# Score products of the pair behind the latent unit, issued at the end of their step

## The diff under test

In the step of the second pair (`FIRST[1]`, behind the latent unit) TensorE issues the score products behind the transposes, the tail and the projection of that step; the score products of other steps stay where they were. VectorE reads the pieces of the projection that are its own (0, 1 and 3) one step later, in the middle of the step.

```diff
@@ -598,15 +598,14 @@
                     pe.wait_ge(m["lg_sb"], NS)
                     pe.wait_ge(m["gk_done"], 1)
 
-                    def step(it, k):
+                    def scores(k):
                         s_ = k // NU
-
                         if k < NT * UN:
                             t, u = unit(k)
                             i, b = t % SUP, s_ % 2
                             if k % NU == 0:
-                                pe.wait_ge(m["proj_a"], at(it, 2 * len(PA), len(PA) * s_ + (pa_before(FV) if k else len(PA))))
-                                pe.wait_ge(m["proj_d"], at(it, 2 * (NPC - len(PA)), (NPC - len(PA)) * (s_ + 1)))
+                                pe.wait_ge(m["proj_a"], len(PA) * s_ + (pa_before(FV) if k else len(PA)))
+                                pe.wait_ge(m["proj_d"], (NPC - len(PA)) * (s_ + 1))
                                 if s_:
                                     pe.wait_ge(m["prev_k"], s_)
                                 else:
@@ -631,6 +630,13 @@
                                                              kt[32 * j:32 * j + 32, b, g2, c0:c0 + P], start=True, stop=True)
                                 last_.then_inc(m["s_ps"], 2)
 
+
+                    def step(it, k):
+                        s_ = k // NU
+
+                        if k % UN != FIRST[1]:
+                            scores(k)
+
                         n = k - LT
                         if 0 <= n < NT * UN:
                             pe.wait_ge(m["p_sc"], n + 1)
@@ -677,6 +683,9 @@
                                 if part == 0 and p == NPC - 1:
                                     last_.then_inc(m["half"], 1)
                             last_.then_inc(m["proj_ps"], 1)
+
+                        if k % UN == FIRST[1]:
+                            scores(k)
 
                         n = k - LP
                         if 0 <= n < NT * UN and n % UN not in FIRST:
@@ -935,6 +944,10 @@
                                     if c % 2:
                                         ins.then_inc(m["s_rd"], 1)
 
+                        ps, p, part = piece(k - 1)
+                        if p is not None and p not in PA and part == KD - 1:
+                            take_piece(it, ps, p, bank[5])
+
                         if k % NU == 0 and 0 < s_ < NS:
                             gates(None, s_)
 
@@ -956,9 +969,6 @@
                         if k != 5:
                             routing(k)
 
-                        ps, p, part = piece(k)
-                        if p is not None and p not in PA and part == KD - 1:
-                            take_piece(it, ps, p, bank[5])
 
                     steps(v, step)
 
```

## What the kernel has to compute

```python
sc = jnp.einsum('bhnid,bhnjd->bhnij', Qb, Kw) / np.sqrt(D)      # local: 64 queries x 128 keys a block
p = jax.nn.softmax(jnp.where(mask[None, None], sc, -jnp.inf), axis=-1)
local = jnp.einsum('bhnij,bhnjd->bhnid', p, Vw)
lsc = jnp.einsum('bhsd,bhnd->bhsn', GQ, GK) / np.sqrt(LAT_HD)   # latent: 64 pooled keys
lp = jax.nn.softmax(jnp.where(lmask[None, None], lsc, -jnp.inf), axis=-1)
rem = jnp.einsum('bhsn,bhnd->bhsd', lp, GV)                     # then @ r_out_w, by heads
out = gl * local + gr * rem                                     # gates: sigmoids of Q
return out @ w_out
```

## The kernel as it stood

| | |
|---|---|
| time, median of 3 | 1120.43 us (1120.16 to 1120.48) |
| the profiled execution: time, span | 1122.89 us, 1121.2 us |
| TensorE busy | 1031.6 us, 92% |
| VectorE busy | 594.5 us, 53% |
| ScalarE busy | 538.3 us, 48% |
| GpSimd busy | 458.8 us, 41% |

### Profiler output for the unedited kernel

The page is one execution under the profiler, slowest core; times in us unless marked ns, Lnnn a source line. Parts: engine busy times, 40 slices in busy tenths (PEclk is TensorE's granted clock), DMA queues, the critical chain, the costliest instruction groups (busy, mean ns, idle before and its releaser), DMA issues. The chain is left out here.

```text
span 1121.2 us, 27795 instructions
## 1 busy us (share of the span) xinstructions
PE 1031.6 (92%) x9640; PEld 856.2 (76%) x9641; DVE 594.5 (53%) x2167; ACT 538.3 (48%) x1735; POOL 458.8 (41%) x409
## 2 busy tenths in 40 slices
PE   5977898988989888689999999999998999999998
PEld 5855666666666665478888888888887888888887
DVE  7667767667676768623333333333332444544444
ACT  2245988989888888622222222222222223332332
POOL 8532987455444547743427071643601111001110
PEclk9988999999999999989999999999998999999999
DMA  8291433101010012143031313404001110111110
GB/s 282 75 329 48 129 120 97 24 9 31 9 24 17 16 23 96 37 150 141 28 140 44 125 41 127 140 28 140 28 15 43 57 58 26 40 47 56 56 38 19
DMA packets 53613, 82.77 MB, mean 74 GB/s; under 512 B 6032, under 2 KB 43024, under 8 KB 53264
## 3 DMA queue, kind: packets, MB, share of 16 engines
q1 hardware_dynamic: 39696, 43.80, 12.5%
q0 software_dynamic: 9600, 33.56, 8.5%
q10 hardware_dynamic: 4224, 4.19, 1.1%
HBM read 48.51 MB, written 26.74 MB: 67 GB/s over the span
## 5 line engine op out<-in xcount | busy, mean ns | idle before, releaser
L1207 PE MATMUL bank<-weights,fxh 128*128 x608 | 168.2, 399 | 1.3 <-DVE fxl L1259 1.2
L1363 PE MATMUL bank<-exh,weights 128*128 128x512 f32 x512 | 160.2, 394 | 2.8 <-PEq L1095 2.8
L1345 POOL DMA_INDIRECT gat<-yg_rows,slot x32 | 30.3, 948 | 245.6 <-DVE acc L1425 204.3
L1207 PEld LDWEIGHTS bank<-weights,fxh 128*128 128x128 f32 x608 | 112.5, 190 | 23.3 <-issue 1.8
L933 DVE CUSTOM_DVE_ANT_0 wraw<-bank,mask 128x128 f32<-128x128 f32 x512 | 117.6, 286 | 21.1 <-PE bank L630 20.5
L1264 DVE TENSOR_TENSOR hs<-sl,bank 128x512 f32<-128x512 f32 x76 | 52.3, 688 | 137.1 <-ACT sl L1131 137.0
L432 POOL TENSOR_TENSOR wraw<-wraw,fs 128x512 f32<-128x512 f32 (+1 forms) x80 | 80.0, 1000 | 92.7 <-DVE fs L955 74.8
L1131 ACT ACTIVATE sl<-bank 128x512 f32<-128x512 f32 x76 | 45.5, 599 | 146.9 <-PE bank L1207 146.9
L1226 PE MATMUL bank<-weights,hth 128*128 x608 | 113.6, 288 | 2.2 <-DVE htl L1271 2.2
L1363 PEld LDWEIGHTS bank<-exh,weights 128*128 128x128 f32 x512 | 97.0, 191 | 23.1 <-issue 3.0
L432 POOL TENSOR_TENSOR prob<-prob,fs 128x512 f32<-128x512 f32 (+1 forms) x80 | 80.0, 1001 | 75.7 <-DVE fs L955 61.5
(11 more groups left out here) (235 smaller groups left out, 2335.7 us busy)
## 6 DMA issues: line engine op xcount, KB each, us to landing
st<-in_w_t POOLq DMA_DIRECT2D x21, 1024.0 KB, 7.7
vs<-v SPq DMA_DIRECT2D x64, 96.0 KB, 2.2
xg_rows<-zrow SPq DMA_DIRECT2D x1, 4864.0 KB, 17.2
xin<-xg_rows SPq DMA_DIRECT2D x38, 128.0 KB, 2.0
yg_rows<-ysb SPq DMA_DIRECT2D x38, 128.0 KB, 1.7
acc<-in_x SPq DMA_DIRECT2D x8, 512.0 KB, 5.2
xn_rows<-xn_t ACTq DMA_DIRECT2D x8, 512.0 KB, 3.3
xn_cols<-xnt SPq DMA_DIRECT2D x1, 4096.0 KB, 11.9
```

Source lines behind the costliest of these rows:

```text
L1207: last_ = T.matmul(bank[2 * q + ab][:], st_[:, k, :], wt[:, bass.ds(par, 1), k, ab, 512 * q:512 * q + 512].rearrange("p o f -> p (o f)"), ...
L1363: last_ = T.matmul(bank[2 * (c % 2) + ab][:], wt[:, B0, k, ab, P * c:P * c + P], xs[:, k, :], start=(n == 0), stop=(n == 3 * KD - 1))
```

## On the chip

Slower: a run takes 3.2% more time than it did.

The kernel became slower: 1153.85 us (1149.47 to 1160.84, 4 runs) against 1120.3 us before (1116.03 to 1120.48, 4 runs); the ratio is 1.0315, with a 95% interval of 1.0256 to 1.0374. The profiled execution took 1155.47 us, its span is 1153.7 us.

A forecast was written before the change was run, and what follows sets the result against it. ScalarE was taken to bound most of an attention tile. A loss of 14 us in projection tiles and up to 4 us in the others, less up to 6 us from later reads, made 12 us: 1132 us, range 1116 to 1143 us.

The forecast's parts named there:

- Slower, since all that stands ahead of the scores delays them: Second pair's step, behind the latent unit: with a projection, scores start 1.27 us later, exponentials about 1.0 us; slower, chance 0.72.
- VectorE's later reads give back up to 6 us: End of step: VectorE no longer waits for a projection; 21 reads at an estimated 0.3 us give back up to 6 us.
- In the other 18 tiles 0.74 us goes ahead, of which 0.5 us is filled, so 0.2 us each: Tiles without a projection in this step: only transposes and tail go ahead of the scores, costing up to 4 us.
- 14 tiles with a projection at 1.0 us: Tiles with a projection in this step, two of four in seven supertiles: exponentials about 1.0 us later each, 14 us.
- The strongest way to the other side: Attention tile bounded by TensorE's order: filled 0.5 us in 32 tiles, VectorE's 6 us; 1098 us, likelier 1109; faster, chance 0.2.
- The premise that ScalarE bounds the tile: Attention stage, tile of about 11.4 us: ScalarE bounds most of it, its exponentials running almost without a gap between latent units.

## Review

### Why the prediction got the direction, and a third of the size

**The main cause.** The kernel lost 33.5 us because the score products behind the latent unit start later, in every tile, and VectorE, which takes everything in order, then works later while TensorE has too little left to do. With the score products late and VectorE's reads of the projection left where they were the kernel took 1167.2 us; with these reads one step later and the scores left where they were ("the late reads alone") 1112.7 us, against 1119.4 us before. In the profiled executions TensorE was idle 22.5 us longer and busy 10.0 us longer with the same products, together the 32.5 us by which the span grew. In the attention, over the same tiles, its waits grew from 41.8 to 63.2 us, by 21.4 us, and its clock was at half in five stretches that the kernel before does not have, in length seven times 3.4 us; at an estimated 1.68 us each these are 11.8 us. The two make 33.2 us, with some 0.2 us of waiting in each stretch counted in both.

**"Slower, since all that stands ahead of the scores delays them": right.** In a step with a projection the scores were to start 1.27 us later and ScalarE's exponentials 1.0 us. In a tile with the same projection of 288 columns (18), counted from the latent maximum, they were 1.40 and 0.99 us later.

**"VectorE's later reads give back up to 6 us": right in size.** Alone they gave 6.7 us.

**"In the other 18 tiles 0.74 us goes ahead, of which 0.5 us is filled, so 0.2 us each": this term failed.** The half microsecond was read off one step, which has a projection, a wait of 1.21 us before the scores, and an early copy of bank 4 by ScalarE. In the kernel before, the tiles without a projection in that step had little or nothing to fill: their scores waited 0.43 us in tiles 19, 23 and 27 (counted from 0) and not at all in the other odd tiles from 3 to 25. Over all tiles nothing was filled: TensorE's waits ahead of the local scores and the transposes were 28.5 us before and 28.8 us after, only that the later ones are for ScalarE's copy and GpSimd's scaling. With the projection put back behind the scores, so that only transposes and tail stood ahead of them, the kernel still took 1134.8 us, 22.1 us more than with the late reads alone; the term had up to 4 us for 18 tiles. The thirteen tiles without a projection in that step from 3 to 27 lost 12.5 us against the late reads alone, 0.27 to 1.44 us each.

**"14 tiles with a projection at 1.0 us": right for the order alone, wrong in time.** At full clock two such tiles, one with 512 columns and one with 288, lost 1.40 and 1.07 us against the late reads alone. Half of the 14 have 512 columns; there the scores started 2.15 us later (tile 16) and not 1.27. With the drops of the clock, the thirteen such tiles from 2 to 26 lost 28.7 us against the late reads alone. Missing was what the emptied time behind the scores does. The sum treated the projection only as something in front, and not as the work that had covered VectorE's read: the transposes of `mix` then waited 29.3 us in 28 waits, 0.9 us before. Making `mix` before the late read took that wait away, but 27.1 us then stood before the next scores; only 13.2 us came back, about what `mix`'s own 0.37 us in 32 tiles would make. So the wait is VectorE's lateness, not the one result that was named.

**The clock was not in the sum at all.** Two like tiles of the slower kernel took 14.10 and 15.78 us, the second with about 3.4 us at 1.2 instead of 2.4 GHz, after TensorE had waited 1.16 and 0.40 us with 0.44 us of products between. The Trainium skill, on the page "TensorE: Matmul & The Clock Gate", section "What's actually happening", ties the engine's two clock levels to how busy it has been; this trace agrees, with a granted clock of 1.00 and 0.50 and nothing between that lasts. Sixteen added products that nothing reads, in the waits of the first tile of every supertile but the first, took all five stretches out of these tiles, but cost 0.62 us in a tile that had had none, and four other tiles fell to half clock: 1151.6 us. What part of the 33.5 us the clock would give back if no tile fell was not measured by itself; 11.8 us is an estimate, the price per stretch times their number.

**The strongest way to the other side, TensorE's order gaining from the filled wait, fell.** The premise that ScalarE bounds the tile was also too narrow: in tile 18 of the kernel before TensorE was the busier, with 10.22 of 11.49 us against ScalarE's 9.96 us. In the kernel after ScalarE waits too, 49.0 us for VectorE's maxima of scores where it was 6.1 us, and what adds up to the loss is TensorE's idle time and its clock.

### What to carry to other kernels

Before work is put into a wait, ask what each piece of it waits for itself, in every kind of step and not in one: here the transposes needed a bank and a scaling that came no sooner than the result that was waited for. Work that is moved ahead of a result is also taken away from behind it, where it may have covered the consumer's latency; both ends have to be priced. And where TensorE is nearly full, price new idle time twice, once as itself and once as the half clock that may follow it. Parts of a change are worth timing one by one: the late reads alone were a gain of 0.6%.

### What the runs showed of the hardware that was not expected

Short waits were enough for the half clock, and not each time: two tiles of the slower kernel with the same waits of 1.16 and 0.40 us took 14.10 us at full clock and 15.78 us with the drop, and the longest wait just ahead of one of its five drops was 2.23 us. The Trainium skill, on the page "TensorE: Matmul & The Clock Gate", section "Why this matters for your kernels", advises against idle gaps between bursts of products, but only against gaps longer than any of these. The trace agrees that drops follow gaps and differs on their length; the measurement decides. With the waits filled in some tiles, drops came in others that had had nearly the same waits without a drop. The lower clock is in every execution: the granted clock over the whole span was 0.969 to 0.972 in the four executions of the slower kernel and 0.979 to 0.989 in the twenty of the kernel before that ran beside the experiments. How many drops each had is known for the profiled ones alone.
